# A mixture stage in another order: units of the other batch between its scores, its output product per token tile, and copies ahead of an exponential

### What does this kernel compute?

```python
h = concat([silu(patches @ W1 + b1) @ W2 + b2, txt], axis=1)
h = h + attention(layernorm(h))                  # 16 heads, alibi, causal
src = layernorm(h)
xn = layernorm(src) * ln1_w + ln1_b
gates = topk_gates(xn @ gate_w, 2)               # 8 experts
q = (einsum('bsd,edh->bseh', xn, q_w) + q_b) * HD ** -0.5
k, v = xn @ k_w + k_b, xn @ v_w + v_b
scores = einsum('bqeh,bkh->beqk', q, k)
rel_s = einsum('bqeh,rh->beqr', q, rel_table)
scores = scores + take_along_axis(rel_s, rel_idx)
ctx = einsum('beqk,bkh->bqeh', softmax(scores), v)
x = src + einsum('bqeh,ehd,bqe->bqd', ctx, o_w, gates) + gates @ o_b
h = h + x + moe_ffn(layernorm(x) * ln2_w + ln2_b)   # 16 experts, 2 chosen
```

### Which lines change?

Two settings move: two units instead of one stand ahead of the attention's output projection, and six instead of seven behind it. In the mixture stage one unit stands behind the scores of each of the first three sequences, the gates' product comes between the two halves of the patch products, and no units stand ahead of the first transposes. The output product of token tile 0 comes behind the value product of sequence 1, that of tile 1 behind the transposes of sequence 3, that of tile 2 stays last. The two value products of sequences 2 and 3 use one PSUM bank, since the output product holds the other. VectorE writes `src` (`normalise_once`) inside the gates' calculation instead of directly behind the second normalisation, and `ones()` behind the last normalisation. ScalarE does the first exponential ahead of the patch activations, and GpSimd takes sum and subtraction of each sequence in turn.

```diff
...
 BIG = 1e30
-FIRST_STEPS, BODY_STEPS = 2, 38
+FIRST_STEPS, BODY_STEPS = 2, 37
 GATES_AT = 2
-FILL_LN, FILL_S2 = 7, 4
+FILL_PROJ, FILL_LN = 2, 6
...
         sp.dma_start(turns[:, :], A["moa_qw"]).then_inc(moa_qw_in.sem, 16)
-        fill(1 + FILL_LN + 1)
+        fill(FILL_PROJ + FILL_LN + 1)
         sp.wait_ge(qe_ps.sem, qe_ps.at(g, EA))
...
                                                       ap=[[PT, NB * NP], [1, PT]])).then_inc(gates_in.sem, 16)
+            if b < NB - 1:
+                fill(1)
         rel_back(NB - 1)
-        fill(FILL_S2 + 2 * NB)
+        fill(7)
         if do_next:
...
-    def patches(g):
+    def patches(g, chunks=range(DC)):
         pe.wait_ge(x_in.sem, x_in.at(g, 16))
-        for m in range(DC):
+        for m in chunks:
             for c in range(PC):
...
-        fill(1)
+        fill(FILL_PROJ)
         pe.wait_ge(y1_dve.sem, y1_dve.at(g, NB))
...
-        def ctx_product(b):
-            for i in range(2):
-                pe.wait_ge(p2T_act.sem, p2T_act.at(g, 2 * b + i + 1))
-                if b:
-                    pe.wait_ge(ctx_act.sem, ctx_act.at(g, 2 * (b - 1) + i + 1))
-                mm(pa[2 + i][:, 0:4 * T], v2[:, b, :], p2T[:, 4 * i * T:4 * (i + 1) * T],
-                   start=True, stop=True).then_inc(ctx_ps.sem, 1)
+        def ctx_product(b, i):
+            pe.wait_ge(p2T_act.sem, p2T_act.at(g, 2 * b + i + 1))
+            if b == 1:
+                pe.wait_ge(ctx_act.sem, ctx_act.at(g, i + 1))
+            elif b >= 2:
+                pe.wait_ge(ctx_act.sem, ctx_act.at(g, 2 * b + i))
+            mm(pa[2 + i if b < 2 else 3][:, 0:4 * T], v2[:, b, :], p2T[:, 4 * i * T:4 * (i + 1) * T],
+               start=True, stop=True).then_inc(ctx_ps.sem, 1)
+        def moa_output(t):
+            pe.wait_ge(ctx_act.sem, ctx_act.at(g, 2 * (t + 2) if t < 2 else 2 * NB))
+            dst = pa[2 + t // 2][0:TT, (t % 2) * D:(t % 2 + 1) * D]
+            for e in range(EA):
+                mm(dst, ctxT[:, e, t * TT:(t + 1) * TT], moa_ow[:, e, :], start=(e == 0), stop=False)
+            last = mm(dst, gates1T[:, t * TT:(t + 1) * TT], moa_ob[:, :], start=False, stop=True)
+            if t:
+                last.then_inc(moa_ps.sem, 1)
...
             s2_scores(b)
+            if b < NB - 1:
+                if b == GATES_AT - 1:
+                    fill(1)
+                elif b == GATES_AT:
+                    pe.wait_ge(g1T_act.sem, g1T_act.at(g, 1))
+                    fill(1)
+                else:
+                    fill(1)
         if do_next:
             pe.wait_ge(sr_act.sem, sr_act.at(g, 2 * NB - 1))
-            patches(g + 1)
+            patches(g + 1, (0,))
         pe.wait_ge(sr_act.sem, sr_act.at(g, 2 * NB))
+        pe.wait_ge(gates_in.sem, gates_in.at(g, 16))
+        mm(pa[3][0:PT, 0:NB * NP], gate_rows[:, :], ident[0:NB * NP, 0:NB * NP],
+           start=True, stop=True).then_inc(gp_ps.sem, 1)
+        if do_next:
+            patches(g + 1, (1,))
         pe.wait_ge(sr_dve.sem, sr_dve.at(g, 2 * NB))
-        pe.wait_ge(g1T_act.sem, g1T_act.at(g, 1))
-        pe.wait_ge(gates_in.sem, gates_in.at(g, 16))
-        mm(pa[2][0:PT, 0:NB * NP], gate_rows[:, :], ident[0:NB * NP, 0:NB * NP],
-           start=True, stop=True).then_inc(gp_ps.sem, 1)
-        fill(FILL_S2)
-        for b in range(NB):
-            fill(1)
+        for b in range(2):
             p2_transposes(b)
             fill(1)
-            ctx_product(b)
+            ctx_product(b, 0)
+            ctx_product(b, 1)
+            fill(1)
+        pe.wait_ge(moa_ow_in.sem, moa_ow_in.at(g, 16))
+        moa_output(0)
+        p2_transposes(2)
+        fill(1)
+        ctx_product(2, 0)
+        half()
+        ctx_product(2, 1)
+        half()
+        p2_transposes(3)
+        moa_output(1)
+        ctx_product(3, 0)
+        half()
+        ctx_product(3, 1)
+        half()
         if do_next:
...
             embeddings(g + 1)
-        pe.wait_ge(ctx_act.sem, ctx_act.at(g, 2 * NB))
-        def moa_output(t):
-            dst = pa[2 + t // 2][0:TT, (t % 2) * D:(t % 2 + 1) * D]
-            for e in range(EA):
-                mm(dst, ctxT[:, e, t * TT:(t + 1) * TT], moa_ow[:, e, :], start=(e == 0), stop=False)
-            last = mm(dst, gates1T[:, t * TT:(t + 1) * TT], moa_ob[:, :], start=False, stop=True)
-            if t:
-                last.then_inc(moa_ps.sem, 1)
-        pe.wait_ge(moa_ow_in.sem, moa_ow_in.at(g, 16))
-        moa_output(0)
+        fill(1)
         if do_next:
             token_major(g + 1)
-        moa_output(1)
         moa_output(2)
...
             fill(1)
-        fill(1)
-        fill(FILL_LN)
+        fill(FILL_PROJ + FILL_LN - 1)
         act.wait_ge(xnT_ps.sem, xnT_ps.at(g, 1))
...
            bias=ln1[:, 1, 0:1]).then_inc(xnT_act.sem, 1)
-        fill(1)
+        fill(2)
         act.wait_ge(k2_ps.sem, k2_ps.at(g, 1))
...
-        def ctx_out(b):
-            for i in range(2):
-                act.wait_ge(ctx_ps.sem, ctx_ps.at(g, 2 * b + i + 1))
-                A_(ctxT[:, 4 * i:4 * i + 4, b * T:(b + 1) * T], pa[2 + i][:, 0:4 * T].rearrange("p (e t) -> p e t", e=4),
-                   ACT.Copy).then_inc(ctx_act.sem, 1)
+        def ctx_out(b, i):
+            act.wait_ge(ctx_ps.sem, ctx_ps.at(g, 2 * b + i + 1))
+            A_(ctxT[:, 4 * i:4 * i + 4, b * T:(b + 1) * T],
+               pa[2 + i if b < 2 else 3][:, 0:4 * T].rearrange("p (e t) -> p e t", e=4),
+               ACT.Copy).then_inc(ctx_act.sem, 1)
...
         for b in range(1, NB):
+            fill(1)
             if b == GATES_AT:
...
             s2_out(b)
-        if do_next:
-            hidden(g + 1, (0,))
         s2_soft(0)
         if do_next:
-            hidden(g + 1, (1,))
-        fill(FILL_S2)
-        for b in range(NB):
-            if b == 0:
-                p2_out(b)
-            if b < NB - 1:
-                s2_soft(b + 1)
+            hidden(g + 1)
+        for b in range(2):
+            p2_out(b)
             fill(1)
-            if b:
-                p2_out(b)
+            s2_soft(b + 1)
+            ctx_out(b, 0)
+            ctx_out(b, 1)
             fill(1)
-            ctx_out(b)
+        s2_soft(3)
+        p2_out(2)
+        fill(1)
+        ctx_out(2, 0)
+        ctx_out(2, 1)
+        fill(1)
+        p2_out(3)
+        ctx_out(3, 0)
+        ctx_out(3, 1)
+        fill(1)
         if do_next:
...
-        s2_sum(1)
-        s2_less_max(1)
-        s2_sum(2)
-        for b in range(NB):
-            if b + 2 < NB:
-                s2_less_max(b + 2)
-            if b + 3 < NB:
-                s2_sum(b + 3)
+        for b in range(1, NB):
+            s2_sum(b)
+            s2_less_max(b)
         if do_next:
...
-    def normalise_twice(g, source, once, twice, n, done, meanwhile):
+    def normalise_twice(g, source, twice, n, done, meanwhile):
...
         last.then_inc(done.sem, 1)
+    def normalise_once(source, once):
         for t in range(NT):
-            last = V.tensor_scalar(once[:, t, :], source[:, t, :], meanvar[:, t, 0:1], rstd[:, t:t + 1],
-                                   ALU.subtract, ALU.mult)
-        step(g, last)
+            V.tensor_scalar(once[:, t, :], source[:, t, :], meanvar[:, t, 0:1], rstd[:, t:t + 1],
+                            ALU.subtract, ALU.mult)
...
                 s1_bias(b + 2, (0, 1))
-        fill(1)
+        fill(FILL_PROJ)
         if not do_b:
...
         dve.wait_ge(res_dve.sem, res_dve.at(g, 2))
-        if do_b:
-            dve.wait_ge(out_free.sem, out_free.at(gb, 16))
-        normalise_twice(g, h_res, src, normed, 2, norm_dve, meanwhile=lambda: fill(4))
+        normalise_twice(g, h_res, normed, 2, norm_dve, meanwhile=lambda: fill(4))
         fill(FILL_LN - 4)
...
                 dve.wait_ge(gp_ps.sem, gp_ps.at(g, 1))
-                V.tensor_copy(gate_pairs[:, :, :], pa[2][0:PT, 0:NB * NP].rearrange("p (b i) -> p b i", b=NB))
+                V.tensor_copy(gate_pairs[:, :, :], pa[3][0:PT, 0:NB * NP].rearrange("p (b i) -> p b i", b=NB))
             dve.wait_ge(s2_tot.sem, s2_tot.at(g, b + 1))
...
-        gates_of(T, NB, EA, 1, gates1[:, :, :], gates1_dve, lambda: s2_out(0))
+        def once_and_scores():
+            if do_b:
+                dve.wait_ge(out_free.sem, out_free.at(gb, 16))
+            normalise_once(h_res, src)
+            s2_out(0)
+        gates_of(T, NB, EA, 1, gates1[:, :, :], gates1_dve, once_and_scores)
         dve.wait_ge(gates1_dve.sem, gates1_dve.at(g, 1))
-        for b in range(1, NB):
-            s2_out(b)
+        fill(1)
+        s2_out(1)
+        fill(1)
+        s2_out(2)
+        fill(1)
...
                         ALU.subtract).then_inc(s2_first.sem, 1)
-        if do_next:
-            hidden(g + 1, (0,))
+        s2_out(3)
         s2_total(0)
-        if do_next:
-            hidden(g + 1, (1,))
-        fill(1)
         s2_factor(0)
-        fill(1)
         s2_top(1)
-        fill(FILL_S2 - 2)
-        for b in range(NB):
```

(51 more changed lines are left out.)

### What did one profiled run look like?

The page is one execution under the profiler, slowest core; times in us unless marked ns, Lnnn a source line. Parts: engine busy times, 40 slices in busy tenths (PEclk is TensorE's granted clock), DMA queues, the critical chain, the costliest instruction groups (busy, mean ns, idle before and its releaser), DMA issues.

```text
span 2005.7 us, 40625 instructions
## 1 busy us (share of the span) xinstructions
PE 1869.5 (93%) x15072; PEld 1542.9 (77%) x15072; DVE 1175.1 (59%) x3027; ACT 779.7 (39%) x1697; POOL 344.0 (17%) x342
## 2 busy tenths in 40 slices
PE   6688999999999999999999999999999999999987
PEld 5566878778787877878788787887878787787867
DVE  3637566475656747565574646647565674756544
ACT  2234343344433344344344333434433344434322
POOL 1112021121202112121121202112120211212110
PEclk8579999999999999999999999999999999999988
DMA  3321312323131222312223131232313123230222
GB/s 102 94 72 48 104 32 71 82 80 92 48 95 45 74 82 76 91 44 79 62 80 84 49 102 37 74 82 80 92 46 93 49 74 82 76 95 29 78 51 60
DMA packets 154126, 144.74 MB, mean 72 GB/s; under 512 B 70753, under 2 KB 141802, under 8 KB 149866
## 3 DMA queue, kind: packets, MB, share of 16 engines
q1 hardware_dynamic: 152042, 136.84, 25.2%
q10 hardware_dynamic: 1920, 5.31, 0.8%
HBM read 109.60 MB, written 32.51 MB: 71 GB/s over the span
## 4 chain that ended last, share of the span: by engine, by line
PE 53%; issue 21%; DVE 11%; DMA 4%; POOL 4%; ACT 3%; SPq 2%; DVEq 0%; POOLq 0%; ACTq 0%
PE pa L718 7%; PE pa L734 6%; PE pa L619 4%; PE pa L632 3%; PE pa L519 3%; PE pa L678 2%; PE pa L645 2%; PE p_up L543 2%; SPq L410 2%; PE pa L472 2%; PE pa L507 2%; PE p_acc L557 2%; DMA rel_scratch<-sr 2%; PE p_up L544 2%; PE p_up L545 2%
## 5 line engine op out<-in xcount | busy, mean ns | idle before, releaser
L906 ACT ACTIVATE hid_hi<-gated 128x324 fp32r<-128x324 f32 x256 | 120.3, 470 | 214.9 <-PE p_acc L560 136.3
L557 PE MATMUL p_acc<-hid_hi,w_hi 128*128 128x324 f32 x512 | 193.2, 377 | 4.5 <-DVE hid_lo L1230 3.5
L1104 POOL TENSOR_TENSOR scores_room<-scores_room,s2max 108x486 f32<-108x486 f32 x128 | 128.3, 1002 | 328.9 <-DVE s2max L1319 328.9
L1230 DVE SCALAR_TENSOR_TENSOR hid_lo<-gated,hid_hi 128x324 fp32r<-128x324 f32 x256 | 174.2, 680 | 14.8 <-ACT hid_hi L906 14.8
L793 PE MATMUL pa<-turns,ctxT 128*108 128x256 f32 x768 | 175.2, 381 | 0.5 <-ACT ctxT L1009 0.5
L543 PE MATMUL p_up<-xn_hi,w_hi 128*128 128x324 f32 x512 | 174.4, 341 | 0.0
L1262 DVE SCALAR_TENSOR_TENSOR gated<-p_up,ff_b,gate 128x324 f32<-128x324 f32 x256 | 140.7, 550 | 53.2 <-PE p_up L545 38.8
L734 PE MATMUL pa<-krel,qeT 128*108 128x242 f32 x768 | 163.5, 369 | 0.0
L1370 DVE COPY sr<-pa 108x484 f32<-108x484 f32 x64 | 42.3, 661 | 206.4 <-PE pa L734 206.4
L544 PE MATMUL p_up<-xn_hi,w_lo 128*128 128x324 f32 x512 | 161.4, 315 | 0.0
L545 PE MATMUL p_up<-xn_lo,w_hi 128*128 128x324 f32 x512 | 160.3, 313 | 0.0
(11 more groups left out here) (170 smaller groups left out, 3843.0 us busy)
## 6 DMA issues: line engine op xcount, KB each, us to landing
gate<-gate_scratch SPq DMA_DIRECT2D x224, 162.0 KB, 3.4
rel_scratch<-sr SPq DMA_DIRECT2D x64, 407.5 KB
turns<-moa_qw_in SPq DMA_DIRECT2D x16, 1024.0 KB, 6.8
turns<-moa_ow_in SPq DMA_DIRECT2D x16, 1024.0 KB, 4.9
xT<-x_in SPq DMA_DIRECT2D x16, 588.0 KB, 5.1
turns<-alibi_in SPq DMA_DIRECT2D x16, 410.1 KB
scores_room<-rel_scratch SPq DMA_DIRECT2D x128, 51.3 KB
out<-src ACTq DMA_DIRECT2D x16, 324.0 KB
```

The lines of the kernel that those rows point to most:

```text
L557: mm(p_acc[m][:, 0:GT], w2_hi[:, e, cols], hid_hi[:, e % 2, :], start=(e == 0), stop=False)
L1104: nc.gpsimd.tensor_tensor(s1[:, b % 2, c], s1[:, b % 2, c], s1max[:, b % 2, c].unsqueeze(2).broadcast_to((PT, NP, T)), ALU.subtract).then_ ...
L1230: V.scalar_tensor_tensor(hid_lo[:, e % 2, :], gated[:, e % 2, :], 0.0, hid_hi[:, e % 2, :].bitcast(F32), ALU.max, ALU.subtract).then_inc(h ...
```

### How long did it take before?

| what | value |
|---|---|
| time, median of 3 runs | 2001.57 us (2001.4 to 2004.1) |
| time of the profiled execution | 2007.51 us |
| span of the profile | 2005.7 us |
| PE busy | 1869.5 us, 93% of the span |
| VectorE (DVE) busy | 1175.1 us, 59% |
| ScalarE (ACT) busy | 779.7 us, 39% |
| GpSimd (POOL) busy | 344.0 us, 17% |
| mean granted clock of PE | 0.965 of full speed |

### Faster or slower?

The kernel now needs 0.54% more time.

| what | before | after |
|---|---|---|
| time, median of 19 runs each | 2005.16 us (1997.72 to 2011.98) | 2016.55 us (2005.44 to 2027.17) |
| ratio after / before | | 1.0054, 95% interval 1.0037 to 1.0072 |
| profiled execution, its time | 2007.51 us | 2027.17 us |
| span of the profile | 2005.7 us | 2025.4 us |

The account below looks back on a forecast made before the run. PE was taken to bound the kernel, busy for 93% of the span. About 3 us won less 2.4 us cost gave net 0.6 to 0.7 us per batch, times 16 about 10 us: 1991 us, range 1970 to 2015.

Parts of the forecast that it names:

- 3 us per batch won: Whole batch: PE's waits for value products, gate logits and projection shrink, about 3 us per batch.
- 2.4 us lost: Mixture stage: later scores, a PSUM bank wait and late read-backs cost about 2.2 us per batch, with matmul switches 2.4.
- PE bounds the kernel, and only its waits can be won: Whole kernel: PE is busy for 93% of the span, so only its remaining waits can be won.
- those of the gate logits and the projection: PE's waits for normalised tokens, 0.8 us per batch, and for the attention's result, 0.6; 0.5 and 0.6 us counted as won.
- that of the value products: Value products wait 1.9 us per batch for copies of the transposed probabilities; most of it goes.
- 1.1 us won ahead of the mixture stage: Projection gets one more unit to hide behind, `src` write leaves VectorE's path to normalised tokens: 0.6 + 0.5 us won.
- The up product's bank costs 0.7 us: Ahead of the gates' transposes, PE waits for VectorE to empty the PSUM bank shared with an up product, 0.7 us.
- The 0.2 us for switches between kinds of matmul: On PE, switching between kinds of matmul raises the cost per batch from about 2.2 to 2.4 us.
- The gates' copy comes 2.5 us later: The gates' copy, which SyncE awaits before reading the first relative scores back, comes some 2.5 us later.
- The first transposes wait 0.8 us: After the scores, the first transposes wait about 0.8 us because the first relative scores are read back later.
- The transposes of sequence 1 wait about 0.7 us more: Behind the first transposes, those of sequence 1 wait about 0.7 us more from the delayed read-back.
- The strongest way to the other side: Read-back later behind extra gate load, transposes of sequences 0 and 1 each wait 1 us longer: about 2013 us; slower: 0.27.

### Why the kernel became slower, and where the prediction failed

The forecast was 1991 us, from 3 us per batch won and 2.4 us lost. The kernel took 2016.55 us against 2005.16 before. The main cause: two of the units that now stand between the scores come ahead of the products that transpose the gates, and SyncE issues the read-back of the relative scores only behind its wait for the copy of the gates. That wait grew from 2.6 to 5.3 us per batch. The softmax of sequence 1 got its data 20.1 us after the first scores' start in place of 16.3, so PE stood 2.6 us per batch ahead of the transposes of sequence 1, and in 11 of 14 batches it then worked at half its clock for a while. With the three units alone put back ahead of the first transposes, the kernel took 1957.87 us. With SyncE alone told to read sequence 0 back before it waits for the gates, it took 1981.74 us.

- *PE bounds the kernel, and only its waits can be won.* Right. Of the waits that the forecast named, those of the gate logits and the projection are gone from the profile, and that of the value products fell from 1.9 to 0.4 us per batch.
- *1.1 us won ahead of the mixture stage, by one more unit behind which the projection's wait hides and by a write of `src` taken off VectorE's path.* About right, with luck on top: 1.0 us were won from the attention scores to the gate logits, and 0.75 us more, which the forecast did not count, from the logits to the first scores. In 6 of the 14 middle batches before, PE worked at a low clock behind its 0.8 us wait for the normalised tokens (0.70 on average over 5.6 us in one of them); after the change no batch shows it. 0.65 us more came behind the stage; no run shows why. In all 2.4 us were won outside it.
- *The up product's bank costs 0.7 us.* Right, though the forecast had no row for it: 0.8 us in every batch. The 0.2 us for switches between kinds of matmul are shown by no run alone. From the first scores to the first transposes, waits left out, the changed kernel took 0.2 us longer than the one with the three units in one block, which would fit.
- *The gates' copy comes 2.5 us later.* Right: it ends 8.8 us after the first scores' start instead of 6.2.
- *The first transposes wait 0.8 us.* About right: 0.70 us on average.
- *The transposes of sequence 1 wait about 0.7 us more.* This step failed: the term was far too small. They waited 2.2 to 2.9 us in every middle batch, 2.6 on average. The forecast carried the copy's delay as far as the first read-back and then put a small addition on it. In SyncE's program the second read-back stands behind the first, behind the gates' reload, and now also behind the DMA that loads the gate of the unit (0.34 us of issue). It began 3.3 us later after the first scores than before, and its six issues took 3.3 us on average instead of 3.1. So the delay grew from 2.7 us at the copy to 3.75 us at sequence 1; what each of these steps gave was not tested singly. PE meanwhile reached that point no later than before (23.2 us after the first scores, against 23.4), two units having been taken from its way.
- *The clock.* It was missing from the sum, the second failure. Behind the new wait PE worked at a granted clock of 0.50 in 11 of 14 batches of the profile. With PE kept busy by unused products in that wait, the clock stayed at 1.00, second to third transposes took 7.60 us instead of 9.52, and the kernel took 2007.88 us. So a wait of 2.6 us cost 4.5 us on average. The Trainium skill, page "TensorE: Matmul & The Clock Gate", section "What's actually happening", says that the array's clock has two levels, 1.2 and 2.4 GHz, and is set by how busy the array has lately been; the 0.50 and 1.00 of this trace agree.
- *The strongest way to the other side.* The forecast named the right mechanism, a read-back that comes still later behind the extra gate load, with the waits of sequences 0 and 1 each 1 us longer and 2013 us. That the number is close is luck. Two waits of 1 us more in 16 batches are 32 us, so 2023 us by the forecast's own sum; sequence 0 waited no longer than counted, sequence 1 waited 1.9 us longer, and the clock was left out. The mechanism had been given too small a chance, since the issues in SyncE's program were not added up one by one.

The sum per batch as measured in the profile, in the forecast's terms: the cost was 6.0 us (bank 0.8, first transposes 0.7, those of sequence 1 2.6, clock 1.9) where the forecast had 2.4; won were 3.9 us (value products 1.5, outside the stage 2.4) where it had 3. Net 2.1 us were lost. Over 14 batches this is 30 us, less 8.4 us gained ahead of them and 1.5 behind them: the 19.7 us between the two profiles.

### What carries over to other kernels?

Work moved ahead on the busiest engine delays what comes behind it there. Follow each such product to every program that waits for it: here SyncE issues its DMAs in program order, and one operand that came 2.7 us later put off every read-back behind it by 2.8 to 3.9 us. Reordering that program, or moving one unit behind the products on which its wait hangs, won 35 and 37 us of 2016.55. Price a wait of TensorE at its length and at the slow stretch that may follow it: here 2.6 us and, on average, 1.9 us more.

### What did the runs show of the hardware that was not expected?

- Waits of TensorE between 2.2 and 2.9 us, inside otherwise dense work, were followed by a clock of half speed or not, and their length alone did not tell: after 2.86 us in one batch second to third transposes took 7.67 us, after 2.84 us in another 10.45, after 2.18 us in a third 9.27.
- SyncE needed 2.9 to 3.7 us to issue the six read-backs of sequence 0 or 1 after the change, about 0.5 us each, one after another; the six of the last sequence took 2.2 us. The Trainium skill, page "DMA: Bandwidth & Descriptors", section "Issuing engines are not separate DMA queues", says that issuing from several engines saves only the sequencer's time for that, which is usually small beside the transfer. Here that time lay on the path; a second issuing engine was not tried.
- An extra float32 product of 188 columns took 0.33 us (ten in 3.35 us), in two records each.
